# Eight-core decoder kernel: self attention split by query tile, one tile carried ahead through cross attention and the experts

## The chip, the cores and the metric

The kernel runs on the 8 cores of one Trainium2 chip. Each core works alone on its share: one of 4 batch items, and half of the 512 tokens of it (256 queries, two tiles of 128; in self attention "tile 0" and "tile 1", index u). Nothing is exchanged between cores. The metric is the device time of the slowest core, in microseconds (us). Each core has five engines with a queue of their own, worked off in order: PE (TensorE, matmuls), DVE (VectorE), ACT (ScalarE), POOL (GpSimd), and SP, which here only issues DMAs. They wait for each other through counting semaphores that the kernel writes out by hand.

## The reference

Six residual blocks with a layer norm after each; what matters here is the second half:

```python
# block 4: causal self attention, 16 heads of 8
scores = jnp.einsum('bhqd,bhkd->bhqk', q, k) * hd ** (-0.5)
weight = jax.nn.softmax(jnp.where(causal, scores, -jnp.inf), axis=-1)
out = jnp.einsum('bhqk,bhkd->bhqd', weight, v)        # then W_proj
# block 5: cross attention to 32 context tokens, 16 heads
att = jax.nn.softmax(jnp.where(mask == 0, -1e-09, Q @ K.T / sqrt(8)), axis=-1)
# block 6: shared expert + 8 experts, gates of the best two, all experts computed
h = jnp.einsum('td,ehd->teh', x_flat, experts_w1)
expert_out = jnp.einsum('teh,edh->ted', jax.nn.silu(h), experts_w2)
```

Before them come a selective state-space block (1), a small convolution block (2) and a quantised feed-forward block (3).

## The kernel before

Blocks 1 to 3 take the first 65 us and are not touched but for semaphores that now share a name. From there on:

**Scores and maxima.** Keys and queries of each head pair p (0 to 7) are stacked by PE (`stack_keys`, `stack_queries`), copied to SBUF by ACT, and multiplied by PE (`scores`, 24 steps, three PSUM banks in turn). DVE takes each row's maximum (`row_maxima`, L900), splits the maxima of a group into three bf16 parts (L910 to L921), PE turns them (`maxima`, L1342), ACT copies them out (`mT`), and SP sends them by DMA into three extra rows of the stacked queries (L380). There are four groups, each for both tiles.

**Turned scores, exponents, values.** With these rows in place PE computes the scores a second time, keys on partitions and already less the maxima (`turned_scores(n)`, L1367, one head pair for both tiles), ACT takes the exponents (two ACTIVATEs per pair), POOL or DVE zeroes the dead half of the diagonal blocks (`live`, L449 and L943), and PE weighs the values (`weigh(g)`, L1388). Both tiles go through each step together.

**Cross attention and experts.** Then, tile by tile but close together: residual and norm (L705 to L716, the power on POOL, L405), `turn_x4`, context scores, softmax on DVE and ACT, `turn_weights`, `weigh_context`, `turn_rows`, `project_context`, norm, `turn_x5`. Then 18 expert steps (9 slices, 2 tiles, alternating): `expand` (L1545), Silu on ACT (`hidden`), `down` (L1557), and a weighted sum on DVE (`added`, L1005). `expand` runs up to 3 steps ahead (`LEAD`). The gates come from `logits`, `chosen` and `weights` on DVE and a Tanh on ACT (`gate_half`).

**Order.** The program order of each engine is the order in which the calls stand in its block; nothing is reordered by a scheduler. `keep_warm(n, bank)` (L1049) puts n matmuls of 128x512 on constant data ("fillers") into PE's queue. From the first `stack_keys` on there are 33 of them.

Of the kernel before, what the change touches and what calls it, by code (L numbers as in the profile page):

```python
# [36 lines left out]
POOL_PAIRS = 5  # L37

KEY_BANKS = (7, 4, 7, 4, 7, 4, 4, 7)
SCORE_BANKS = (2, 3, 0)  # L40
MAX_BANKS = (6, 7, 1, 1)
TURNED_BANKS = ((4, 6),) * 4 + ((2, 0), (4, 6), (2, 0), (4, 6))
TURNED_AHEAD = (None, 0, 1, 2, None, 3, 4, 5)
VALUE_BANKS = (7, 1)
NE = 8
SLICES = NE + 1
STEPS = [(0, 0), (1, 0)] + [(e + 2 * (1 - u), u) for e in range(SLICES - 2) for u in (0, 1)] + [(SLICES - 2, 1), (SLICES - 1, 1)]
LEAD = 3
HIDDEN_BANKS = (0, 6, 7, 1)
DOWN_BANKS = ((2, 5), (3, 4))  # L50
# [32 lines left out]
def decoder(nc, a, shapes, out):  # L83
    with ExitStack() as ctx:
# [115 lines left out]
        smax = sb("smax", [P, QUADS, NU, 2, 2])  # L200
        srest = sb("srest", [P, QUADS, NU, 2, 2])
        sparts = sb("sparts", [P, QUADS, NU, 2, 3, 2], BF16)
        mT = sb("mT", [12, QUADS, Q], BF16)
        prob = decay_mem(0, [4, 2, LATER])
        prob0 = hid_mem(0, [4, 2, Q])
        pvs = mix_mem(0, [2, Q])
        rden = sb("rden", [P, 2, NU * 4, 2])
        attq = mix_mem(2 * Q, [2, NU, D // 2])
# [21 lines left out]
        act_h = level_mem(0, [LEAD + 1, FC, P])  # L230
# [26 lines left out]
        ln_dt = sem("ln_dt")  # L257
# [23 lines left out]
        w_rounded, w_quant = sem("w_rounded"), sem("w_quant")  # L281
# [14 lines left out]
        hT_last = sem("hT_last")  # L296
# [91 lines left out]
        def _(pool):  # L388
# [25 lines left out]
            pool.wait_ge(z_act, 2)  # L414
# [40 lines left out]
        def _(act):  # L455
# [1265 lines left out]
```

## Time and profile before

| | us |
|---|---|
| median of 3 runs (158.9 to 160.09) | 159.15 |
| the profiled execution, whole | 160.26 |
| its span on the slowest core (core 2) | 158.4 |
| spans of the 8 cores | 155.4 to 158.4 |
| PE busy, of the span | 138.9 (88%) |
| DVE, ACT, POOL busy | 88.4, 75.9, 34.5 |
| mean granted TensorE clock of the cores | 0.993 to 1.000 |

The profile is of one execution. A row gives the start, the duration, the engine and the line of a group of instructions; L457 on ACT, L405 on POOL and L1049 on PE are lines of helpers. The end of a matmul is modelled and lies a little after the moment at which PE can issue the next one, so the spacing of the starts is the better price of a PE step. The cores differ only ahead of the attention (the input loads); from the first `stack_keys` on they keep the same intervals.

### The profile page before, as it was taken

The numbers are of one execution on the slowest core, as the hardware profiler recorded it, in microseconds if no ns is written. First come the engines' busy times: TensorE is split into PE (matmuls) and PEld (weight loads), VectorE is DVE, ScalarE is ACT, GpSimd is POOL, SyncE is SP. The second block draws the span as 40 slices with busy tenths as digits, with TensorE's granted clock in tenths as the row PEclk, the third lists the DMA queues.
The fourth block names the chain that finished last, engine by engine and source line by source line (L and its number), as shares of the span: only waits on it lengthen the run. The fifth ranks groups of instructions, "written<-read, shape, count | busy, mean of one in ns | idle before, by whom it ended". The sixth has DMA issues, their size and how long they took to land.

```text
span 158.4 us, 3093 instructions; the slowest of 8 cores (155.4 to 158.4 us)
## 1 busy us (share of the span) xinstructions
PE 138.9 (88%) x1160; PEld 93.2 (59%) x1172; DVE 88.4 (56%) x305; ACT 75.9 (48%) x163; POOL 34.5 (22%) x53
## 2 busy tenths in 40 slices
PE   0399899999898899789999999998998999999970
PEld 0236446667573355464334355753566999999970
DVE  0055249965559997735997882535954652111251
ACT  3038875649601555365666588621372533333310
POOL 8100058015462000307402445002010000000011
PEclk9999999999999999999999999999999999999999
DMA  5299900029999900000000000000000000000000
GB/s 118 52 252 273 361 17 6 0 70 305 280 293 326 422 16 0 0 4 0 0 3 0 6 2 6 0 0 4 0 0 0 2 4 0 0 4 2 0 11 24
DMA packets 2873, 11.34 MB, mean 72 GB/s; under 512 B 473, under 2 KB 1321, under 8 KB 2346
## 3 DMA queue, kind: packets, MB, share of 16 engines
q1 hardware_dynamic: 2570, 10.88, 21.6%
q10 hardware_dynamic: 288, 0.26, 0.7%
q8 instruction: 9, 0.15, 0.4%
q14 instruction: 6, 0.05, 0.1%
HBM read 10.98 MB, written 0.13 MB: 70 GB/s over the span
## 4 chain that ended last, share of the span: by engine, by line
PE 57%; DVE 16%; DMA 10%; issue 6%; ACT 5%; POOL 2%; SPq 1%; POOLq 0%; DVEq 0%; ACTq 0%
PE bank L1545 10%; PE bank L1557 8%; DMA s_pack_ffn<-in_pack_ffn 6%; PE bank L1327 4%; DMA xT<-in_xT 3%; PE bank L1049 3%; PE bank L1293 3%; PE bank L1367 2%; PE bank L1388 2%; PE bank L1123 2%; PE bank L1305 2%; DVE hid_mem L853 2%; DVE x L716 2%; DVE stats L705 2%; PE bank L1125 2%
## 5 line engine op out<-in xcount | busy, mean ns | idle before, releaser
L405 POOL TENSOR_TENSOR rstd<-var,minus_half 128x2 f32<-128x2 f32 (+1 forms) x12 | 7.5, 624 | 73.4 <-DVE var L710 73.4
L457 ACT ACTIVATE level_mem<-bank 128x512 f32<-128x512 f32 (+2 forms) x30 | 12.7, 435 | 21.0 <-PE bank L1545 18.7
L1049 PE MATMUL bank<-warm 128*128 128x512 bf16 x77 | 20.3, 380 | 0.5 <-issue 0.3
L1545 PE MATMUL bank<-x5T,experts 128*128 128x128 f32 x144 | 19.1, 277 | 0.5 <-ACT x5T L457 0.5
L1557 PE MATMUL bank<-experts,level_mem 128*128 128x128 f32 x144 | 18.7, 275 | 0.0
L1545 PEld LDWEIGHTS bank<-x5T,experts 128*128 128x128 f32 x144 | 17.4, 192 | 0.6 <-issue 0.6
L900 DVE CUSTOM_DVE_ANT_0 level_mem<-bank,s_pack_sel 128x512 bf16<-128x512 f32 (+1 forms) x32 | 16.4, 553 | 2.4 <-PE bank L1327 2.3
L1557 PEld LDWEIGHTS bank<-experts,level_mem 128*128 128x128 f32 x144 | 17.4, 192 | 0.0
L1005 DVE SCALAR_TENSOR_TENSOR hq_mem<-bank,gates,hq_mem 128x128 f32<-128x128 f32 x16 | 5.6, 351 | 17.8 <-PE bank L1557 17.8
L1049 PEld LDWEIGHTS bank<-warm 128*128 128x128 bf16 x87 | 7.9, 98 | 8.2 <-issue 1.1
L1056 PE MATMUL bank<-xT,w_in 128*128 128x512 f32 x8 | 6.5, 989 | 6.5 <-DMA w_in<-in_w_in 6.5
L457 ACT ACTIVATE decay_mem<-bank 128x896 f32<-128x896 f32 (+1 forms) x12 | 9.7, 823 | 2.9 <-PE bank L1367 1.7
L733 DVE SCALAR_TENSOR_TENSOR conv_mem<-bank,s_pack_conv,conv_mem 128x511 f32<-128x511 f32 (+2 forms) x6 | 4.4, 747 | 9.6 <-ACT conv_mem L457 9.5
L412 POOL TENSOR_TENSOR decay_mem<-decay_mem,token_mem 128x512 f32<-128x512 f32 x4 | 5.6, 1415 | 18.0 <-ACT decay_mem L457 18.0
L1056 PEld LDWEIGHTS bank<-xT,w_in 128*128 128x128 f32 x8 | 2.5, 330 | 9.5 <-issue 9.5
L449 POOL TENSOR_TENSOR decay_mem<-decay_mem,s_pack_sel 128x384 int32<-128x384 int32 x5 | 5.0, 999 | 13.7 <-ACT decay_mem L457 13.7
L1327 PE MATMUL bank<-chan_mem,conv_mem 48*128 48x512 bf16 (+1 forms) x32 | 7.4, 329 | 0.6 <-issue 0.3
L705 DVE BATCH_NORM_STATS2 stats<-bank 128x6 f32<-128x128 f32 x12 | 3.2, 292 | 7.5 <-PE bank L1529 3.5
L457 ACT ACTIVATE chan_mem<-bank,s_pack_att 128x512 bf16<-128x512 f32 x8 | 5.5, 691 | 3.5 <-PE bank L1293 3.5
L1293 PE MATMUL bank<-token_mem,s_pack_sel 128*128 128x512 bf16 x22 | 6.1, 382 | 0.0
L1367 PE MATMUL bank<-conv_mem,chan_mem 51*128 51x64 bf16 (+3 forms) x64 | 5.8, 232 | 0.1
L716 DVE TENSOR_SCALAR x<-bank,mv,rstd 128x128 f32<-128x128 f32 x12 | 4.5, 405 | 1.3 <-POOL rstd L405 1.3
(249 smaller groups left out, 267.9 us busy)
## 6 DMA issues: line engine op xcount, KB each, us to landing
experts<-in_w SPq DMA_DIRECT2D x3, 1536.0 KB, 18.5
s_pack_sel<-in_pack_sel SPq DMA_DIRECT2D x1, 1712.0 KB, 10.6
s_pack_ffn<-in_pack_ffn SPq DMA_DIRECT2D x1, 768.0 KB, 9.3
s_pack_cross<-in_pack_cross SPq DMA_DIRECT2D x1, 748.0 KB, 11.2
s_pack_lev<-in_pack_lev SPq DMA_DIRECT2D x1, 576.0 KB, 5.6
s_pack_mem<-in_pack_mem SPq DMA_DIRECT2D x1, 576.0 KB, 12.0
s_pack_out<-in_pack_out SPq DMA_DIRECT2D x1, 384.0 KB, 9.8
s_pack_bc<-in_pack_bc SPq DMA_DIRECT2D x1, 320.0 KB, 4.4
```

The lines of the kernel that those rows point to most:

```text
L405: pool.tensor_tensor(rstd[:, k - 1, tt], var[:, k - 1, tt], minus_half[:, tt], ALU.pow).then_inc(rstd_ready[k - 1], 1)
L457: return nc.scalar.activation(out_, in_, func, **kw)
L705: last = V.bn_stats(stats[:, k - 1, t], source(t))
L716: V.tensor_scalar(dst[:, t], source(t), mv[:, k - 1, t, 0:1], rstd[:, k - 1, t:t + 1], ALU.subtract, ALU.mult).then_inc(x_ready[k - 1], 1)
L900: last = V.tensor_tensor_reduce(out=masked_scores[:, n % 4, lo:lo + keys], in0=dst[:, lo:lo + keys], in1=tri_q[:, T - keys:], scale=1.0, s ...
L1049: mmul(bank[free][:], warm[:, 0:P], warm[:], start=True, stop=True)
L1056: mmul(bank[c][:], w_in[:, c * P:(c + 1) * P], xT[:], start=True, stop=True).then_inc(xz_ready, 1)
L1293: last = mmul(bank[KEY_BANKS[p]][:], sel_k[:, p, i], part[0][i][:], start=i == 0, stop=i == 2)
L1327: last = mmul(dst[:, lo:lo + keys], stack_q[at(par), p, u * P:(u + 1) * P], stack_k[at(par), p, 0:keys], start=True, stop=True)
L1367: last = mmul(dst, stack_k[at(par, 3), n, t * P:(t + 1) * P], stack_q[at(par, 3), n, t * OWN:Q], start=True, stop=True)
L1545: last = mmul(dst[:, c * P:(c + 1) * P], experts[:, e, c * P:(c + 1) * P], x5T[:, u * P:(u + 1) * P], start=True, stop=True)
L1557: last = mmul(bank[DOWN_BANKS[u][e % 2]][:, 0:P], act_h[:, n % 4, c], experts[:, e, FF + c * P:FF + (c + 1) * P], start=c == 0, stop=c == ...
```

## The change

Tile 0's causal attention needs only half of the keys, so the change runs tile 0 alone through attention, cross attention and its nine expert steps, and tile 1 behind it:

- The 24 score steps are reordered (`SCORES`) and the maxima go out in five groups (`GROUPS`): two for tile 0, three for tile 1. Scores and turned maxima share the three banks (`ROTATION`).
- Tile 0 has its own turned scores, exponents and weighing: four groups of two pairs (`near_turned`, `near_exponents`, `near_weigh`), in banks 4 and 5 alone. Tile 1 has eight pairs of one ACTIVATE each.
- Tile 0's residual, cross attention and norms stand between tile 1's turned scores and weighings. Tile 1's stand between tile 0's expert steps.
- Expert steps go tile 0 first, all nine, then tile 1; `LEAD` is 2, with three hidden banks.
- 36 fillers: one ahead of each score step from 12 on, one in each `turned_scores`, 16 single ones.
- ACT switches its function table once more to Exp and back to Silu among tile 0's expert steps, for tile 1's softmax.
- Some copies go from ACT to DVE (`pvs`, `attT`, `x4T` of tile 0), some buffers and semaphores are shared differently.

The core of the diff (PE's order from the last score groups on, and the other engines' at the same places):

```diff
-STEPS = [(0, 0), (1, 0)] + [(e + 2 * (1 - u), u) for e in range(SLICES - 2) for u in (0, 1)] + [...]
-LEAD = 3
+STEPS = [(e, u) for u in (0, 1) for e in range(SLICES)]
+LEAD = 2
+HIDDEN_BANKS = (4, 3, 1)
+GROUPS = ((0, 0, 4), (0, 4, 4), (1, 0, 4), (1, 4, 2), (1, 6, 2))
+TURNED_BANKS = (6, 6, 6, 2, 6, 2, 6, 2)
 # POOL
+            for g in range(POOL_QUADS):
+                live(0, g)
+            rstd_of(4, 0, slice(0, 1))
+            for n in range(POOL_PAIRS):
+                live(1, n)
+            rstd_of(5, 0, slice(0, 1))
+            rstd_of(4, 1, slice(1, 2))
+            rstd_of(5, 1, slice(1, 2))
 # ACT: exponents(5), then
+            context_weights(0)
+            exponents(NPAIR - 2)
+            context_rows(0)
+            exponents(NPAIR - 1)
+            act.preload_act_table(ACT.Silu)
+            turned_x5(0)
 # DVE
+            row_maxima(18, 19)
+            values_of(0)
+            parts_of_maxima(3, nothing, nothing)
 ...
+            row_maxima(22)
+            self_stats(0)
+            row_maxima(23)
+            norm_apply(4, 0, (0,), residual, x4)
+            parts_of_maxima(4, nothing, nothing)
 ...
+            live(1, 6)
+            norm_stats(5, (0,), residual)
+            live(1, 7)
+            norm_apply(5, 0, (0,), residual, x5)
+            values_of(1)
+            weighed(1)
+            turned_weighed(1)
+            logits(0)
+            self_stats(1)
+            norm_apply(4, 1, (1,), residual, x4)
+            added(0)
+            chosen(0)
 ...
+            added(6)
+            added(7)
+            logits(1)
+            chosen(1)
+            added(8)
 # PE
+                    if n >= 12:
+                        mmul(dst, warm[:, 0:P], warm[:], start=True, stop=True)
 ...
+            near_turned(0)
+            scores(12)
+            near_turned(1)
 ...
+            near_turned(2)
+            near_turned(3)
+            maxima(2)
 ...
+            scores(21)
+            keep_warm(1, SECOND[0])
+            turn_weighed(0)
+            scores(22)
+            attended(0)
+            scores(23)
+            keep_warm(1, SECOND[0])
+            turned_scores(1)
+            turn_x4(0)
+            maxima(4)
+            turned_scores(2)
+            score_context(0)
+            weigh(0)
+            turned_scores(3)
+            keep_warm(1, FIRST[0])
+            turned_scores(4)
+            weigh(1)
+            turned_scores(5)
+            keep_warm(2, FIRST[0])
+            turn_weights(0)
+            turned_scores(6)
+            weigh_context(0)
 ...
+            expand(0)
+            gate(0)
+            attended(1)
+            expand(1)
+            down(0)
+            turn_x4(1)
+            expand(2)
+            down(1)
 ...
+            turn_weights(1)
+            expand(5)
+            weigh_context(1)
+            down(4)
+            expand(6)
+            turn_rows(1)
+            down(5)
+            project_context(1)
+            expand(7)
+            down(6)
+            turn_x5(1)
+            expand(8)
+            down(7)
+            gate(1)
+            expand(9)
+            down(8)
```

Three places in the engines' queues, with the semaphores that each row waits for. First DVE at the end of the fourth maxima group: before, the last score maxima and the parts stand alone (smax<-bank is a maximum, sparts a part).

```order
L900 ISA level_mem,smax<-bank,s_pack_sel 128x256
L900 ISA smax 128x1
L910 CAST sparts<-smax 128x4x2 [waits s_max]
L911 TENSOR_TENSOR srest<-smax,sparts 128x8 [waits link]
L916 CAST sparts<-srest 128x4x2 [waits link]
L921 TENSOR_TENSOR sparts<-srest,sparts 128x4x2 [waits link]
L935 COPY mix_mem<-bank 128x256 [waits pv_done]
```

Now (with `COPY mix_mem` = `values_of(0)`, and after it the parts of group 3):

```order
L925 ISA level_mem,smax<-bank,s_pack_sel 128x512 [waits s_max,s_ps]
L925 ISA smax 128x1
L1027 COPY mix_mem<-bank 128x256 [waits pv_done_u0]
L935 CAST sparts<-smax 128x2x2 [waits s_max]
L936 TENSOR_TENSOR srest<-smax,sparts 128x2x2 [waits link]
L941 CAST sparts<-srest 128x2x2 [waits link]
L946 TENSOR_TENSOR sparts<-srest,sparts 128x2x2 [waits link]
```

The copy of tile 0's weighed values has moved ahead of the parts of the fourth group. PE takes its turn of these parts (L1403, before L1342) right behind the score step that DVE has to look at first; before it came behind a whole `weigh`:

```order
L1388 MATMUL bank<-decay_mem,vpad 32x64 x4
L1342 MATMUL bank<-s_pack_lmask,sparts 12x128 [waits mp_ready,mT_sb]
L1342 MATMUL bank<-s_pack_lmask,sparts 12x128
L1367 MATMUL bank<-conv_mem,chan_mem 128x192 [waits s_max,appended]
L1367 MATMUL bank<-conv_mem,chan_mem 128x192
```

Now:

```order
L1391 MATMUL bank<-warm 128x512 [waits mT_sb,k_stacked,q_stacked]
L1394 MATMUL bank<-chan_mem,conv_mem 128x512
L1403 MATMUL bank<-s_pack_lmask,sparts 12x128 [waits mp_ready,s_max]
L1391 MATMUL bank<-warm 128x512 [waits s_max,k_stacked,q_stacked]
L1394 MATMUL bank<-chan_mem,conv_mem 128x512
```

What stood between the last score step and the turn of its maxima, turned scores and a weighing, has gone to other places. Second, PE ahead of the first `expand` (L1545 before, L1581 now): before, the norm of x5 (`turn_x5`, L1533) comes after tile 1's `weigh_context` and three fillers.

```order
L1529 MATMUL bank<-s_pack_cross,hq_mem 128x128 [waits co_ready]
L1520 MATMUL bank<-vblk,hq_mem 128x144 [waits cpT_sb]
L1520 MATMUL bank<-vblk,hq_mem 128x144
L1520 MATMUL bank<-vblk,hq_mem 128x144 [waits cpT_sb]
L1520 MATMUL bank<-vblk,hq_mem 128x144
L1049 MATMUL bank<-warm 128x512 x3
L1525 MATMUL bank<-s_pack_bc,mix_mem 128x128 [waits co_scaled]
L1533 MATMUL bank<-s_pack_bc,x 128x128 [waits x5_ready]
L1545 MATMUL bank<-x5T,experts 128x128 [waits x5T_sb,experts_loaded]
```

Now (L1565 `project_context(0)`, L1569 `turn_x5(0)`, L1461 `weigh(3)` of tile 1, L1518 and L1523 the turns of tile 1's weighed values):

```order
L1565 MATMUL bank<-s_pack_cross,hq_mem 128x128 [waits co_ready]
L1111 MATMUL bank<-warm 128x512 x2
L1569 MATMUL bank<-s_pack_bc,x 128x128 [waits x5_ready]
L1461 MATMUL bank<-decay_mem,vpad 32x128 [waits live_dve_u1,live_pool_u1]
L1461 MATMUL bank<-decay_mem,vpad 32x128 x11
L1461 MATMUL bank<-decay_mem,vpad 32x64 x4
L1111 MATMUL bank<-warm 128x512
L1518 MATMUL bank<-s_pack_bc,mix_mem 128x128 [waits pvs_ready]
L1518 MATMUL bank<-s_pack_bc,mix_mem 128x128
L1523 MATMUL bank<-s_pack_bc,mix_mem 128x128 [waits attq_ready]
L1525 MATMUL bank<-x,s_pack_mem 64x128 x2
L1581 MATMUL bank<-x5T,experts 128x128 [waits x5T_sb,experts_loaded]
```

Two fillers now stand between the projection and the turn that needs its norm, and the end of tile 1's attention stands ahead of the first `expand`. Third, ACT among the expert steps (`level_mem<-bank` is a `hidden`): before, only the gates' Tanh (`gexp`) and the copy of x5T stand between them.

```order
L457 ACTIVATE level_mem<-bank 128x512 [waits h_ps] x2
L457 ACTIVATE x5T<-bank 128x128 [waits x5T_ps]
L457 ACTIVATE level_mem<-bank 128x512 [waits h_ps]
L457 ACTIVATE gexp<-glog,gsum 128x8 [waits gsub_ready]
L457 ACTIVATE level_mem<-bank 128x512 [waits h_ps]
L457 ACTIVATE level_mem<-bank 128x512 [waits e_ps,h_ps]
L457 ACTIVATE gexp<-glog,gsum 128x8 [waits gsub_ready]
L457 ACTIVATE level_mem<-bank 128x512 [waits e_ps,h_ps] x13
```

Now, from `hidden(3)` on (L702 to L705 and L664: the table loads and tile 1's softmax):

```order
L467 ACTIVATE level_mem<-bank 128x512 [waits e_ps,h_ps]
L703 ACT_TABLE_LOAD
L467 ACTIVATE x<-x 128x512 [waits cs_sub]
L664 ACT_TABLE_LOAD
L467 ACTIVATE hq_mem<-bank 128x2x128 [waits cpT_ps] x2
L467 ACTIVATE level_mem<-bank 128x512 [waits e_ps,h_ps]
L467 ACTIVATE hq_mem<-bank 128x128 [waits coT_ps]
L467 ACTIVATE level_mem<-bank 128x512 [waits e_ps,h_ps] x2
L467 ACTIVATE x5T<-bank 128x128 [waits x5T_ps]
L467 ACTIVATE level_mem<-bank 128x512 [waits e_ps,h_ps]
L467 ACTIVATE gexp<-glog,gsum 128x8 [waits gsub_ready]
L467 ACTIVATE level_mem<-bank 128x512 [waits e_ps,h_ps] x10
```

Tile 1's copies, its exponents, two table loads and its Tanh now stand between tile 0's `hidden` steps; the Tanh stands one `hidden` ahead of the end of tile 0's slices.

## Rows read from the trace of the kernel before

**Rows 1.** Busy time by stretch, core 2: stretch, length, each engine's busy time, clock

```profile
71.55:106.20 34.65, 33.14 (x321) 17.06 (x324) 23.40 (x97) 21.92 (x41) 12.09 (x14) 1.00 0.01 2
106.20:120.35 14.15, 12.49 (x61) 7.04 (x60) 9.46 (x24) 5.18 (x12) 1.66 (x3) 1.00 0.00 1
120.35:153.70 33.35, 33.33 (x295) 33.01 (x295) 11.54 (x49) 11.52 (x21) 1.10 (x2) 1.00 0.01 1
153.70:158.40 4.70, 0.00 (x0) 0.00 (x0) 1.32 (x5) 0.00 (x0) 0.55 (x1) 1.00 0.10 30
sum 86.85, PE 78.96 PEld 57.12 DVE 45.73 ACT 38.63 POOL 15.39; mean PE 19.74 PEld 14.28 DVE 11.43 ACT 9.66 POOL 3.85
```

**Rows 2.** Chain that ended last, core 2: start, us, what

```profile
106.18 0.31 DVE stats L705
...
106.97 0.55 POOL rstd L405
...
108.17 0.42 DVE x L716
108.64 0.33 PE bank L1498
...
119.57 0.34 PE bank L1533
119.93 0.29 ACT x5T L457
120.35 1.13 PE bank L1545 x8
...
147.42 0.89 PE bank L1557 x8
```

**Rows 3.** Timeline of PE: start, us, line, shapes, count

```profile
88.15 0.39 PE L1049 MATMUL bank<-warm 128*128 128x512 bf16 x1
88.47 0.39 PE L1327 MATMUL bank<-chan_mem,conv_mem 48*128 48x512 bf16 x2
...
98.10 0.71 PE L1367 MATMUL bank<-conv_mem,chan_mem 51*128 51x192 bf16 x8
98.74 0.44 PE L1457 MATMUL bank<-s_pack_bc,mix_mem 128*128 128x128 f32 x2
```

**Rows 4.** ACT's groups by form: busy us, mean ns, idle before

```profile
L457 ACT ACTIVATE level_mem<-bank 128x512 f32<-128x512 f32 x18 | 10.7, 597 | 18.7 <-PE bank L1545 18.7
L457 ACT ACTIVATE decay_mem<-bank 128x896 f32<-128x896 f32 x8 | 7.4, 919 | 1.9 <-PE bank L1367 1.7
```

**Rows 5.** DVE's groups by form

```profile
L900 DVE CUSTOM_DVE_ANT_0 level_mem<-bank,s_pack_sel 128x512 bf16<-128x512 f32 x16 | 10.6, 685 | 1.7 <-PE bank L1327 1.7
L935 DVE COPY mix_mem<-bank 128x256 f32<-128x256 f32 x1 | 0.4, 424 | 3.6 <-PE bank L1388 3.6
```

**Rows 6.** Timeline of DVE: two of the parts of a maximum, and `chosen(0)`, first and last

```profile
94.17 0.17 DVE L916 CAST sparts<-srest 128x8 bf16<-128x8 f32 x1
94.38 0.17 DVE L921 TENSOR_TENSOR sparts<-srest,sparts 128x8 bf16<-128x8 f32 x1
...
123.50 0.22 DVE L983 TENSOR_TENSOR hq_mem<-hq_mem,s_pack_cross 128x64 f32<-128x64 f32 x1
...
124.87 0.15 DVE L989 TENSOR_SCALAR gsum<-gsum 128x1 f32<-128x1 f32 x1
```

**Rows 7.** POOL's `live` products by form

```profile
L449 POOL TENSOR_TENSOR decay_mem<-decay_mem,s_pack_sel 128x384 int32<-128x384 int32 x5 | 5.0, 999 | 13.7 <-ACT decay_mem L457 13.7
L449 POOL TENSOR_TENSOR hid_mem<-hid_mem,s_pack_sel 128x128 int32<-128x128 int32 x5 | 2.3, 457 | 0.0
```

**Rows 8.** Timeline of ACT around an earlier table load

```profile
40.11 0.72 ACT L457 ACTIVATE wdq<-wtmp,magic 128x512 bf16<-128x512 f32 x1
40.86 1.28 ACT L537 ACT_TABLE_LOAD   x1
42.15 0.29 ACT L457 ACTIVATE kcol<-bank,s_pack_conv 128x32 f32<-128x32 f32 x1
```

**Rows 9.** Busy time by stretch, core 0, after its last matmul; clock third from the end

```profile
152.00:154.00 2.00, 0.00 (x0) 0.00 (x0) 0.89 (x4) 0.00 (x0) 0.55 (x1) 1.00 0.11 33
154.00:156.00 2.00, 0.00 (x0) 0.00 (x0) 0.00 (x0) 0.00 (x0) 0.00 (x0) 0.55 0.13 37
```

More of the change, by code:

```diff
@@ L687, in _ @@
             hidden(3)
+            act.preload_act_table(ACT.Exp)
+            context_weights(1)
             hidden(4)
+            context_rows(1)
+            hidden(5)
+            hidden(6)
+            turned_x5(1)
+            hidden(7)
             gate_half(1)
-            for n in range(5, len(STEPS)):
+            hidden(8)
+            for n in range(9, len(STEPS)):
                 hidden(n)
@@ L888, in _, with row_maxima @@
             V.tensor_copy(stack_q[:, 0], bank[1][:, 0:Q]).then_inc(q_sb, 1)
-            def row_maxima(g, first, end):
-                for k in range(first, end):
-                    n = 6 * g + k
+            def row_maxima(*which):
+                for n in which:
+                    u, p, s = SCORES[n]
                     dve.wait_ge(s_ps, n + 1)
@@ L945, in _, with live @@
-            for u in range(NU):
-                dve.wait_ge(pvT_ps, 2 + u)
-                weighed(1, 4 * u, 4 * u + 4)
-            for u in range(NU):
+                mark = steps[0]
+                later()
+                dve.wait_ge(link, mark)
+                V.tensor_tensor(pieces[:, :, 2], remainder, pieces[:, :, 1], ALU.subtract).then_inc(mp_ready, 1)
+            def live(u, n):
+                dve.wait_ge(exp_done[u], n + 1)
+                diagonal = diagonals(u, n)
+                V.tensor_tensor(diagonal, diagonal, live_as(live_k, u), ALU.min).then_inc(live_dve[u], 1)
@@ new lines, in near_turned, with turned_scores @@
+                last.then_inc(st_ps[0], 1)
+            def turned_scores(n):
+                ahead = TURNED_AHEAD[n]
+                if ahead is not None:
+                    pe.wait_ge(exp_done[1], ahead + 1)
+                elif n == 0:
+                    pe.wait_ge(k_stacked, NPAIR)
+                else:
+                    pe.wait_ge(s_max, len(SCORES))
+                keep_warm(1, TURNED_BANKS[n])
+                pe.wait_ge(appended, 32 * (3 + max(0, n // 2 - 1)))
+                for t in range(NT):
+                    first = max(P, t * OWN)
+                    for par in range(2):
+                        last = mmul(bank[TURNED_BANKS[n] + par][:, t * P:t * P + Q - first], stack_k[at(par, 3), n, t * P:(t + 1) * P],
+                                    stack_q[at(par, 3), n, first:Q], start=True, stop=True)
+                last.then_inc(st_ps[1], 1)
```

671 lines of the change are left out of this document (317 added, 354 removed).

## The prediction

> **What bounds it now.** I read the busy time by stretch first, then the chain of waits, then timelines and groups for prices. From the first `stack_keys` to the last `down` PE is the bound: in 82.15 us (71.55 to 153.70) it is busy 78.96 [rows 1]. It idles 1.51 us in the attention stretch, 1.66 in the cross-attention stretch, 0.02 in the expert steps, 3.19 in all. DVE (45.73 us) and ACT (38.63) have room, but they decide when PE may go on. The chain ends with an expert step, 0.89 us for four matmuls [rows 2], and a tail of 4.70 us that the change leaves as it is.
>
> **A ceiling on the gain.** PE's useful work stays the same: the same columns of scores, turned scores, weighing, cross attention and experts, cut in other pieces. Fillers go from 33 to 36; 512 columns at 2.4 GHz are 0.21 us, so 0.64 more. If PE never waited it would need 78.96 + 0.64 = 79.6 us instead of 82.15. So the change can win at most 2.5 us, however well it hides latency: the 14.15 us of the cross-attention stretch look like a chain of latencies, but 12.49 of them are PE time in this kernel, fillers among it, and the new kernel queues as many fillers elsewhere. What is left to count is the waits that the new order puts into PE's queue.
>
> **Prices.** A consumer on ACT or DVE starts at a matmul's modelled end, and that lies 0.1 (bf16) to 0.2 us (f32) behind PE's next issue; PE starts 0.13 us after ACT's end (119.93 + 0.29 to 120.35) and 0.05 after DVE's (108.17 + 0.42 to 108.64) [rows 2]. PE, start to start: a lone filler 0.32, a `turned_scores` of 1280 columns 0.64 [rows 3], of which 0.53 are columns; a new one of 896 columns is 0.37 + 0.11, with its filler 0.80; a late score step with its filler 0.32 + 0.21 = 0.53, as are two fillers; an expand or down 0.89. ACT: an exponent of 896 columns 0.92, of 512 0.60 [rows 4]; the new one of 768 lies between, 0.81. DVE: a score maximum 0.69, the values' copy 0.42 [rows 5], a set of parts 3 x 0.21 + 0.17 = 0.80, `chosen` 1.52 (123.50 to 125.02) [rows 6], the three operations of `logits` 0.6 at the same rate. Norm: statistics to power 0.79, power 0.55 + 0.05, apply to PE 0.47 [rows 2]. POOL: `live` of 128 elements 0.46, of 384 1.00 [rows 7]; the 256 of a tile 1 pair between, 0.73.
>
> **The waits in the attention stretch.** Each is a chain from the PE step that starts it to the one that needs it, less what PE has queued between.
> - `near_turned` uses one pair of banks, so each waits for the exponents before it: 0.1 + 0.81 + 0.13 = 1.04. Ahead of the second stands one score step (0.53): 0.5 is left; ahead of the fourth nothing: 1.04. Sum 1.55.
> - `maxima(3)` stands right behind the score step it needs: 0.1 + maximum 0.69 + values' copy 0.42 + parts 0.80 = 2.0, with no cover. Behind it on PE hangs everything of both tiles.
> - `turn_x4(0)`: 0.3 + 0.79 + 0.60 + 0.47 = 2.16 after `attended(0)`; a score step, a filler and a `turned_scores` cover 1.65: 0.55. Then `maxima(4)`: its parts come behind this norm on DVE: 0.65.
> - `weigh(1)`: after `turned_scores(3)` 0.1 + 0.92 + 0.13 + 0.73 + 0.1 = 1.98; a filler and a `turned_scores` cover 1.12: 0.85.
> - `turn_weights(0)`: the softmax exponent stands behind `exponents(5)` on ACT: 0.1 + 0.92 + 0.60 + 0.13 = 1.75; two fillers cover 0.53: 1.2.
> - `turn_x5(0)`: the norm, 2.16; two fillers cover 0.53: 1.6.
> - Ahead of `expand(0)`: values' copy 0.3 + 0.42 + 0.1 less a filler, 0.5; then the turn, reciprocal and product (each like the smallest DVE rows, 0.3) with hops, 0.85. Sum 1.35.
> - The start of the stretch (scores waiting for stacked keys, the first maxima) stays much as before: 1.4, near the 1.51 that it idles now.
>
> Sum 11.15 us. The DMA of the maxima adds nothing by my count: where PE needs a group, its turn is 2.6 us or more back.
>
> **The waits in the expert steps.** Here before idles 0.02.
> - `turn_x4(1)`: the norm's 2.16 and a bit of `logits` ahead of it on DVE, less expand and down (1.78): 0.6. `down(1)` needs `chosen(0)`, which stands behind this norm: 0.25 + 1.52 + 0.1 less a turn and an expand: 0.7.
> - Two table loads around tile 1's softmax: a load takes 1.28 us, and the next ACTIVATE starts at its end (40.86 + 1.28, then 42.15) [rows 8]. They hold up `hidden(4)`, but PE has `down(3)` and `expand(5)` in that time: 0.4 are left at `turn_weights(1)` and `weigh_context(1)`.
> - `down(5)`: `hidden(5)` stands behind `context_rows(1)` on ACT, which needs the `turn_rows(1)` just ahead of `down(5)` on PE: 0.2 + 0.28 + 0.60 + 0.13 = 1.2, no cover.
> - `turn_x5(1)` 0.3 and `down(7)` 0.3, by the same counts.
> - `down(8)`: `hidden(8)` stands behind the Tanh of `gate_half(1)`, and that behind `gate(1)`, `added(7)`, `logits(1)` and `chosen(1)`: 0.25 + 0.27 + 0.6 + 1.52 + 0.1 + 0.30 + 0.60 + 0.13 = 3.75, less `expand(9)` and the gate: 2.7. It is longer than the whole ceiling.
>
> Sum 6.2 us. From step 10 on nothing but experts is left, and the pace is 0.89 again.
>
> By the Trainium skill (ScalarE: Activation LUTs, "What ACT_TABLE_LOAD costs") each switch of the set costs a drain of about 1.38 us beside the 1.28 of the load. The row shows the load and no gap on either side [rows 8]; with the drain, the two new switches would cost PE about 2.7 us more, and I go by the row.
>
> **The sum.** 79.6 + 11.15 + 6.2 = 96.95 us for a stretch that took 82.15: 14.8 more. The profiled execution's 160.26 becomes 175.1. The median of the runs is 1.1 below that execution, so **174.0 us**. Bounds: the new exponents lie between 0.60 and 0.92, the `live` product between 0.46 and 1.00; that moves four waits by 0.2 to 0.3, about 1 us each way. There are some thirty hops on these chains; if a hop cost nothing (0.13 each), the sum would fall by 4, to 170; a handoff that I missed, of the size of those found (1 to 2 us), lifts it to 176 to 178. Its own range is 169 to 179.
>
> **Rivals.**
> - Faster: the overlap works as drawn, PE reaches each handoff when its data are there, and the time falls to the ceiling: 160.26 - 2.5 - 1.1 = 156.6. The place is PE's queue from `near_turned` to `down(8)`, and it decides where all waits together stay under 2.5 us. For it speaks that DVE and ACT are busy little more than half of the time; against it that `down(8)` alone has 2.7 and `maxima(3)` 2.0, by rows of the same operations on the same sizes.
> - Half of the waits: PE runs later than I count ahead of many handoffs, because cut pieces cost more issue time, and this time is cover. Then 8 to 9 us of waits are left: 160.26 + 8.7 - 2.6 - 1.1 = 165. For it: a lone filler already costs 0.32 and not 0.21. Against: what PE spends there it spends.
> - The clock falls. Now the granted clock is 1.00 (2.4 GHz) in all stretches with work [rows 1]. On core 0 it is still 1.00 over the 2 us after the last matmul and 0.55 over the next two [rows 9]. The waits here are 0.3 to 2.7 us, mostly followed by work; if the clock falls at `down(8)` or in the thick of the attention waits, each us of PE work at 1.2 GHz costs another. Some 3 to 6 us of such work give 177 to 180. The Trainium skill (TensorE: Matmul & The Clock Gate, Part 1) has the lower rate as the state after idling.
> - The drains of the table switches count: 176.7.
>
> **How the numbers follow.** Waits as counted 0.62; half of them 0.16; clock 0.07; drains 0.05; not slower by over 1% 0.10 (0.06 faster by over 1%, 0.04 within 1%, which is about what a measurement of this kernel can tell from no change). The first four are all slower by over 1%: 0.90. The predicted time is that of the first, 174.0. The range 165 to 180 reaches to the half case below and the clock case above; outside are the 0.10 and the edges of the others, some 0.08.
>
> **What the new profile would show.** The first `expand` at about 126 us on a core where it now starts at 120.35 (71.55 + 41.8 of PE work + 11.15, and some issue time), and the last `down` ending some 43 us later instead of 33. PE idle ahead of `maxima(3)` 2 us released by DVE's parts, ahead of `turn_x5(0)` 1.6 released by DVE's norm, ahead of `down(8)` 2.7 released by ACT, ahead of `down(5)` 1.2 released by ACT. Total PE busy near 139.5, as now. It would be wrong if PE's busy time fell (the work is not the same), or if these rows showed idle time below 0.5 us each.

## The result and the profile after

The changed kernel takes **190.8 us** (median; 188.2 to 192.1), the kernel before on the same chip 159.0: a ratio of 1.193 with a 95% interval of 1.182 to 1.205. It is slower, as forecast, but 16.8 us above the 174.0 forecast and 10.8 above the end of the range. Ratios, here and below, are to the kernel before on the same chip (159.0 to 160.1) and leave out executions in which a whole die was disturbed or the time lay well above the kernel's fastest, while the medians have them all, so for e4 and e10 the ratio says more.

The page of the changed kernel (its slowest core, core 6): first the span and PE's busy time, then PE's busy tenths and the granted clock in 40 slices of 4.65 us.

```profile
span 185.9 us, 3279 instructions; the slowest of 8 cores (180.4 to 185.9 us)
...
PE 154.8 (83%) x1258; PEld 97.1 (52%) x1258; DVE 92.8 (50%) x309; ACT 75.3 (41%) x156; POOL 34.4 (18%) x51
...
PE   0699899999889889984879599987868998959991
...
PEclk9999999999999999999555555579999999999998
```

PE's busy time was to stay near 139 us. It is 154.8, with the same work and three fillers more. The last line says why: in six slices the clock is at 5 tenths, 1.2 GHz instead of 2.4, and there the same matmul takes longer.

Busy time by stretch on core 6, in the columns of [rows 1]; the granted clock stands third from the end:

```profile
71.15:89.00 17.85, 13.56 (x89) 6.07 (x87) 12.79 (x52) 10.13 (x19) 7.53 (x6) 1.00 0.00 1
89.00:123.00 34.00, 30.61 (x189) 12.11 (x189) 16.25 (x52) 5.20 (x9) 2.70 (x4) 0.50 0.01 2
123.00:139.01 16.01, 11.52 (x181) 6.87 (x171) 3.82 (x13) 7.59 (x11) 2.86 (x4) 1.00 0.00 1
139.01:181.83 42.82, 38.68 (x319) 36.32 (x317) 15.94 (x60) 15.27 (x28) 1.65 (x3) 1.00 0.01 3
181.83:185.90 4.07, 0.00 (x1) 0.00 (x0) 1.33 (x5) 0.00 (x0) 0.55 (x1) 0.83 0.05 16
```

From the first `stack_keys` (71.15) to the first `expand` (139.01) the changed kernel needs 67.9 us where before needs 48.8 [rows 1]; half of that stretch, 34 us, runs at 0.50. The expert steps take 42.8 where before takes 33.35. The forecast had about 54.5 (first `expand` at about 126 us) and 43. So the length of the expert part came out as forecast on this core (the other seven take 44.3 to 44.5, with 3.4 us at half clock), and nearly the whole miss lies ahead of the first `expand`.

PE's timeline on core 6, with its idle time before a step and what ended it:

```profile
85.24 0.39 PE L1391 MATMUL bank<-warm 128*128 128x512 bf16 x1
...
89.17 0.27 PE L1403 MATMUL bank<-s_pack_lmask,sparts 128*24 128x128 bf16 x1 [2.60 <-DVE sparts L946]
...
89.77 0.63 PE L1391 MATMUL bank<-warm 128*128 128x512 bf16 x1
...
97.48 0.50 PE L1415 MATMUL bank<-conv_mem,chan_mem 51*128 51x128 bf16 x8 [0.97 <-ACT hid_mem L467]
...
106.42 0.26 PE L1403 MATMUL bank<-s_pack_lmask,sparts 128*12 128x128 bf16 x1 [1.89 <-DVE sparts L946]
...
125.64 0.97 PE L1461 MATMUL bank<-decay_mem,vpad 128*32 128x128 f32 x32 [0.97 <-POOL decay_mem L451]
...
128.83 0.66 PE L1547 MATMUL bank<-s_pack_bc,hid_mem 128*128 128x128 f32 x4 [1.05 <-ACT hid_mem L467]
...
135.49 0.33 PE L1569 MATMUL bank<-s_pack_bc,x 128*128 128x128 f32 x1 [1.56 <-DVE x L739]
138.38 0.33 PE L1523 MATMUL bank<-s_pack_bc,mix_mem 128*128 128x128 f32 x1 [0.68 <-DVE mix_mem L957]
...
144.48 1.13 PE L1593 MATMUL bank<-experts,level_mem 128*128 128x128 f32 x8 [0.50 <-DVE gsum L1001]
...
156.51 1.16 PE L1593 MATMUL bank<-experts,level_mem 128*128 128x128 f32 x8 [0.85 <-ACT level_mem L467]
...
165.43 1.16 PE L1593 MATMUL bank<-experts,level_mem 128*128 128x128 f32 x8 [2.17 <-ACT level_mem L467]
```

Here the counted waits stand one below the other, near their sizes: `near_turned(3)` 0.97, `maxima(3)` 1.89, `weigh(1)` 0.97, `turn_weights(0)` 1.05, `turn_x5(0)` 1.56, `down(1)` 0.50, `down(5)` 0.85, `down(8)` 2.17. One row is not in the count at all: 2.60 us ahead of `maxima(1)`, at 89.17. Behind it a filler takes 0.63 us; one ahead of it, at 85.24, took 0.39.

What held `maxima(1)` up, in DVE's timeline on the same core:

```profile
86.12 0.17 DVE L935 CAST sparts<-smax 128x8 bf16<-128x8 f32 x1
86.33 1.26 DVE L936 TENSOR_TENSOR srest<-smax,sparts 128x8 f32<-128x8 f32 x1
87.62 1.20 DVE L941 CAST sparts<-srest 128x8 bf16<-128x8 f32 x1
88.86 0.17 DVE L946 TENSOR_TENSOR sparts<-srest,sparts 128x8 bf16<-128x8 f32 x1
```

and in POOL's:

```profile
86.31 2.49 POOL L451 TENSOR_TENSOR hid_mem<-hid_mem,s_pack_sel 128x512 int32<-128x512 int32 x2 [9.45 <-ACT hid_mem L467]
```

Operations on 8 elements took 1.2 us instead of 0.17, twice. POOL runs the two `live` products of tile 0 in just that time, 1.25 us each: DVE's second operation ends at 87.59, POOL's first product at about 87.56; the third ends at 88.82, POOL's second at 88.80. Each small operation waits for the product that began before it.

The sign of this stood in the trace of the kernel before, in rows that I had not read. DVE's timeline there, core 2:

```profile
89.52 0.46 DVE L916 CAST sparts<-srest 128x8 bf16<-128x8 f32 x1
```

and POOL's:

```profile
88.96 0.99 POOL L449 TENSOR_TENSOR decay_mem<-decay_mem,s_pack_sel 128x384 int32<-128x384 int32 x1 [1.44 <-ACT decay_mem L457]
```

The cast ends at 89.98, the product at 89.95. I had taken the price of the parts from the 0.17 of [rows 6]. Even there the two operations just ahead of the rows shown, at 93.42 and 93.76, took 0.30 and 0.38 us and end 0.02 us behind POOL's products.

The Trainium skill (SBUF — State Buffer, "Who interferes with whom") has DVE and GpSimd share one pair of SBUF ports, which a DVE instruction with two SBUF inputs or in a two-port mode needs: who issues first holds it for the whole instruction, and the other is blocked. These rows agree, to 0.03 us.

### The profile page after: what moved, and what is told of

Same layout as the page of the kernel before. It is cut to its first block, busy times and chain, and to the rows that moved or that the text cites. A ratio compares the mean times of both kernels' runs of the same rounds, so it can differ in the third digit from the quotient of the medians.

```text
span 185.9 us, 3279 instructions; the slowest of 8 cores (180.4 to 185.9 us)
## 1 busy us (share of the span) xinstructions
PE 154.8 (83%) x1258; PEld 97.1 (52%) x1258; DVE 92.8 (50%) x309; ACT 75.3 (41%) x156; POOL 34.4 (18%) x51
## 4 chain that ended last, share of the span: by engine, by line
PE 50%; DVE 19%; issue 12%; DMA 8%; ACT 6%; POOL 2%; SPq 1%; POOLq 0%; ACTq 0%; DVEq 0%
PE bank L1111 5%; DMA s_pack_ffn<-in_pack_ffn 5%; PE bank L1394 4%; PE bank L1391 3%; PE bank L1593 3%; DMA xT<-in_xT 3%; PE bank L1355 3%; PE bank L1461 2%; PE bank L1581 2%; DVE level_mem L925 2%; PE bank L1143 2%; DVE x L739 2%; PE bank L1446 2%; DVE stats L728 2%; POOL rstd L409 2%
## 5 line engine op out<-in xcount | busy, mean ns | idle before, releaser
L925 DVE CUSTOM_DVE_ANT_0 level_mem<-bank,s_pack_sel 128x512 bf16<-128x512 f32 (+1 forms) x32 | 16.9, 556 | 17.1 <-PE bank L1394 17.0
L1111 PE MATMUL bank<-warm 128*128 128x512 bf16 x78 | 24.3, 414 | 0.3 <-ACT decay_mem L467 0.3
L1593 PE MATMUL bank<-experts,level_mem 128*128 128x128 f32 x144 | 19.3, 278 | 3.5 <-ACT level_mem L467 3.0
L467 ACT ACTIVATE level_mem<-bank 128x512 f32<-128x512 f32 (+2 forms) x30 | 12.4, 434 | 21.2 <-PE bank L1581 18.8
L1581 PE MATMUL bank<-x5T,experts 128*128 128x128 f32 x144 | 19.3, 277 | 0.0
L1581 PEld LDWEIGHTS bank<-x5T,experts 128*128 128x128 f32 x144 | 17.6, 193 | 0.3 <-issue 0.2
L1111 PEld LDWEIGHTS bank<-warm 128*128 128x128 bf16 x78 | 7.4, 101 | 8.9 <-issue 2.6
L1394 PE MATMUL bank<-chan_mem,conv_mem 48*128 48x512 bf16 (+1 forms) x32 | 10.5, 403 | 0.7 <-issue 0.7
L1118 PE MATMUL bank<-xT,w_in 128*128 128x512 f32 x8 | 5.8, 891 | 6.1 <-DMA w_in<-in_w_in 6.1
L1394 PEld LDWEIGHTS bank<-chan_mem,conv_mem 48*128 48x128 bf16 x32 | 2.4, 96 | 9.3 <-issue 8.5
L1391 PE MATMUL bank<-warm 128*128 128x512 bf16 x12 | 7.2, 596 | 0.0
L467 ACT ACTIVATE hid_mem<-bank 128x768 f32<-128x768 f32 x4 | 3.2, 811 | 8.5 <-PE bank L1415 8.5
L451 POOL TENSOR_TENSOR decay_mem<-decay_mem,s_pack_sel 128x256 int32<-128x256 int32 x6 | 4.4, 728 | 9.5 <-ACT decay_mem L467 9.5
```

The lines of the kernel that those rows point to most:

```text
L467: return nc.scalar.activation(out_, in_, func, **kw)
L925: last = V.tensor_tensor_reduce(out=masked_scores[:, n % 4, lo:lo + keys], in0=dst[:, lo:lo + keys], in1=tri_q[:, T - keys:], scale=1.0, s ...
L1111: mmul(bank[free][:], warm[:, 0:P], warm[:], start=True, stop=True)
L1118: mmul(bank[c][:], w_in[:, c * P:(c + 1) * P], xT[:], start=True, stop=True).then_inc(xz_ready, 1)
L1391: mmul(dst, warm[:, 0:P], warm[:], start=True, stop=True)
L1394: last = mmul(dst[:, i * Q:i * Q + keys], stack_q[at(s), pair, u * P:(u + 1) * P], stack_k[at(s), pair, 0:keys], start=True, stop=True)
```

## The experiments

Theory A: waits as counted, one more from POOL and DVE hindering each other, and PE's gaps close together make the clock fall. Theory B: the clock falls for the new order as such, whatever PE does in its gaps. All edits are to the changed kernel, but for the kernel without fillers. The table gives, over the 8 cores of each profiled execution, the stretches from the first `stack_keys` to the first `expand` and from there to the last `down`; the time at half clock is worked out from the granted clock in steps of 1 us.

| kernel | median, us | ratio to before (95%) | to the first `expand` | of it at half clock | expert steps |
|---|---|---|---|---|---|
| before | 159.0 | 1 | 48.8 | 0 | 33.3 |
| changed | 190.8 | 1.193 (1.182 to 1.205) | 63.2 to 67.9 | 17 to 34 | 42.8 to 44.5 |
| e1_live_later | 189.0 | 1.185 (1.177 to 1.194) | 56.2 to 68.8 | 3 to 44 | 42.8 to 46.6 |
| e2_hole_filled | 185.5 | 1.163 (1.152 to 1.175) | 58.1 to 63.3 | 3 to 20 | 42.8 to 44.5 |
| e3_hole_alone | 190.7 | 1.190 (1.184 to 1.197) | 64.9 to 68.7 | 24 to 38 | 42.8 to 44.5 |
| e4_gate_later | 185.5 | 1.151 (1.148 to 1.155) | 56.2 to 65.8 | 3 to 34 | 41.0 |
| e5_filled | 176.6 | 1.109 (1.101 to 1.117) | 54.8 to 55.1 | 0 to 1 | 42.8 to 44.5 |
| e8_filled_both_at_once | 178.7 | 1.118 (1.108 to 1.128) | 57.0 to 57.1 | 0 | 42.8 to 44.5 |
| e10_early_fillers | 186.8 | 1.150 (1.138 to 1.161) | 59.0 to 63.8 | 14 to 29 | 42.8 to 46.7 |
| e11_late_fillers | 179.5 | 1.127 (of the medians, no interval) | 54.8 to 58.6 | 0 to 10 | 42.8 to 44.5 |
| e7_filled_orders | 172.6 | 1.085 (1.077 to 1.093) | 54.8 to 55.0 | 0 | 39.9 |
| e9_maxima_later | 171.7 | 1.074 (1.063 to 1.084) | 54.0 to 54.2 | 0 | 39.9 |
| e6_before_bare | 166.0 | 1.039 (1.028 to 1.051) | 50.5 to 56.7 | 10 to 27 | 33.3 to 35.9 |

**One gap, or the order? (e1, e2, e3)**

```diff
 e1, GpSimd:
+            pool.wait_ge(mp_ready, 2)
             for g in range(POOL_QUADS):
                 live(0, g)
 e2, TensorE, without the edit of e1:
             near_turned(1)
+            keep_warm(12, 7)
             maxima(1)
 e3, with the edit of e1, TensorE:
             near_turned(1)
+            pe.wait_ge(live_pool[0], 2)
             maxima(1)
```

> GpSimd starts its first masking product live(0, 0) only after VectorE has finished the parts of the second group of maxima. In the changed kernel the two run at once and two of the 8-element operations of the parts take 1.26 and 1.20 us instead of 0.17. Theory A (the two engines hinder each other; PE then idles 2.60 us ahead of maxima(1), and this idle time makes the clock fall): the parts are back at 0.17 us an operation, PE idles under 1 us ahead of maxima(1), the granted clock stays 1.00 from 89 to 121 us, and the time falls by the 2.1 us and by some 11 to 13 us of work at half clock, from 190.8 to 174 to 178 us. Theory B (the clock falls for what the changed order does on average, not for this one gap, or the next gap, 1.9 us ahead of maxima(3), makes it fall as well): only the 2.1 us go, 188 to 189 us, with half clock over 20 to 33 us as before.

> The two engines still run at once and the parts are still late, but 12 more fillers (512 columns, 0.21 us each at 2.4 GHz) stand ahead of maxima(1) in PE's queue, so that PE works through the gap of 2.60 us. Theory A: the clock stays at 1.00, PE's busy time there rises by 2.5 us of fillers that cost nothing, and the time falls by the work at half clock alone, to 176 to 180 us. Theory B: the time stays at 190 us, or rises by part of the fillers.

> As e1_live_later, but PE waits ahead of maxima(1) until GpSimd has done its two products (about 2.9 us), so the gap is there without the slow VectorE operations. Theory A: the clock falls right behind the gap as in the changed kernel, and the time is 188 to 192 us. Theory B, and a theory C by which the two slow operations and not the gap matter: no difference to e1_live_later but the 2.4 us of the gap itself.

In e1 the slow operations are gone. DVE's timeline on core 4:

```profile
85.26 0.17 DVE L937 TENSOR_TENSOR srest<-smax,sparts 128x8 f32<-128x8 f32 x1
85.46 0.17 DVE L942 CAST sparts<-srest 128x8 bf16<-128x8 f32 x1
```

So POOL was their cause, and PE's gap ahead of `maxima(1)` is 0.49 us instead of 2.60. Yet the time hardly moves: 189.0, and on 6 of the 8 cores the clock falls at the same place. Theory A, in the form of one gap, missed here, while e2 moved part of the way (185.5; on 6 cores the clock holds for another 12 us, to `maxima(3)`), and e3 is back at 190.7 with the gap and without the slow operations. The time of e3 does not decide, as e1 and the 2.4 us of the gap alone would give 191.4; its clock falls within 20 us of the first `stack_keys` on all 8 cores, in e1 on 6. PE's timeline in e1, core 4, shows what was left:

```profile
83.14 0.50 PE L1395 MATMUL bank<-chan_mem,conv_mem 48*128 48x256 bf16 x4 [0.50 <-issue]
...
85.14 0.34 PE L1416 MATMUL bank<-conv_mem,chan_mem 51*128 51x128 bf16 x8 [0.27 <-ACT hid_mem L468]
85.98 0.27 PE L1404 MATMUL bank<-s_pack_lmask,sparts 128*24 128x128 bf16 x1 [0.49 <-DVE sparts L947]
86.18 0.61 PE L1112 MATMUL bank<-warm 128*128 128x512 bf16 x1
```

The filler at 86.18 is at half clock already. Three gaps of 0.27 to 0.50 us within 3.3 us precede it, and one of 0.91 ahead of `maxima(0)` at 79.6. Busy time by stretch in e1, core 1 first and then core 4 (PE first of the busy times, clock third from the end):

```profile
84.00:87.00 3.00, 2.24 (x25) 0.94 (x22) 2.76 (x16) 1.99 (x5) 0.47 (x1) 1.00 0.00 0
87.00:98.00 11.00, 8.15 (x100) 3.55 (x98) 7.58 (x27) 1.83 (x4) 2.03 (x2) 1.00 0.01 3
...
84.00:87.00 3.00, 2.24 (x21) 0.75 (x18) 2.35 (x12) 1.83 (x3) 1.03 (x1) 0.81 0.00 0
87.00:98.00 11.00, 10.03 (x79) 3.91 (x78) 5.38 (x16) 1.77 (x3) 1.46 (x2) 0.50 0.01 3
```

Both cores run the same program with the same gaps: counted from each core's own first `stack_keys`, in steps of 1 us, PE's busy time on the two agrees within 0.01 us up to the fall. Core 1 keeps its clock, core 4 does not. So such gaps do not settle the fall on any one core; with eight cores and the slowest counting, some cores get it each time. A second theory was open again: perhaps not the gaps but the order (theory B).

**All gaps filled (e5), and the two halves of the fillers (e10, e11)**

```diff
 e5, with the edit of e1, TensorE; e10 has those up to near_weigh(0), e11 the rest
+            keep_warm(3, 5)
             maxima(0)
...
             scores(9)
+            keep_warm(2, 5)
             scores(10, 11)
...
+            keep_warm(1, 7)
             near_turned(1)
+            keep_warm(2, 7)
             maxima(1)
...
+            keep_warm(1, 7)
             near_weigh(0)
...
+            keep_warm(4, 7)
             near_turned(3)
...
+            keep_warm(8, 7)
             maxima(3)
...
+            keep_warm(3, SECOND[0])
             turn_x4(0)
+            keep_warm(4, 5)
             maxima(4)
...
+            keep_warm(4, FIRST[0])
             weigh(1)
             turned_scores(5)
-            keep_warm(2, FIRST[0])
+            keep_warm(7, FIRST[0])
             turn_weights(0)
...
-            keep_warm(2, SECOND[0])
+            keep_warm(9, SECOND[0])
             turn_x5(0)
...
-            keep_warm(1, SECOND[0])
+            keep_warm(2, SECOND[0])
             turn_values(1)
+            keep_warm(3, SECOND[0])
             turn_weighed(1)
```

> As e1_live_later, with 54 more fillers put ahead of those PE steps at which PE idles 0.2 to 1.9 us from 76 us to the first expand (sized by those rows, 0.21 us each). Nothing comes sooner by it; PE only works where it idled. Theory A, now in the form that the earlier runs leave: not one gap but PE's falling activity over several of them lowers the clock, each core at another moment. Then with the gaps filled the clock is 1.00 on all cores from 72 us to the first expand, and the time is that of my count of the waits, 174 to 177 us. Theory B (the changed order itself, by its mix of small matmuls, lowers the clock, whatever PE does in its gaps): half clock over 14 us or more on most cores as before, 185 to 190 us.

> As e1_live_later, with only the first 9 of the fillers of e5_filled, those ahead of the steps up to maxima(1) and right behind it (2.3 us of gaps between 76 and 88 us). Theory A (the clock falls where PE's gaps lie close together, on each core at another moment): it holds up to about 98 us on all cores, and falls on most of them at the gap of 1.9 us ahead of maxima(3) or behind; the time lies between e1_live_later and e5_filled, 181 to 186 us. Rival (only the long gaps matter, so these nine do nothing): half clock from 84 to 88 us as in e1_live_later, 188 to 190 us.

> As e1_live_later, with only the other 39 fillers of e5_filled, those from near_turned(3) on. Theory A: the clock falls at 84 to 88 us on most cores, since the gaps there are as before, and comes back while PE works without gaps behind them; 181 to 186 us. Rival (only the long gaps matter): the clock holds and the time is that of e5_filled, 176 to 178 us.

(The fillers of e5 are 48, not the 54 that the expectation names.) Busy time by stretch in e5, core 2:

```profile
68.77:123.58 54.81, 53.96 (x498) 25.37 (x496) 31.07 (x114) 22.79 (x39) 13.08 (x14) 1.00 0.01 2
123.58:166.41 42.83, 38.67 (x319) 36.31 (x317) 15.96 (x60) 15.26 (x28) 1.65 (x3) 1.00 0.01 3
```

PE works 48 instructions more, none of which computes anything, and the time falls by 12.4 us against e1, to 176.6. The clock is 1.00 up to the first `expand` (on core 0 after its first 0.6 us), which comes 54.8 us after the first `stack_keys` on seven cores and 55.1 on the eighth. Theory B falls: the order is the same. The fillers early and late do their part each. In e10, core 4, the clock holds where PE has no gaps and falls behind the next ones; in e11, core 5, it falls early and comes back:

```profile
84.00:88.00 4.00, 4.00 (x37) 1.54 (x36) 2.53 (x13) 1.53 (x3) 2.50 (x2) 1.00 0.02 5
88.00:98.00 10.00, 7.13 (x83) 3.11 (x83) 6.92 (x23) 2.04 (x4) 0.00 (x0) 1.00 0.00 1
98.00:108.00 10.00, 9.65 (x42) 3.25 (x43) 5.46 (x20) 1.83 (x2) 1.81 (x3) 0.51 0.01 2
```

```profile
84.00:88.00 4.00, 3.00 (x39) 1.50 (x38) 3.13 (x16) 1.78 (x3) 1.95 (x2) 0.93 0.02 5
88.00:98.00 10.00, 10.00 (x95) 3.82 (x84) 5.32 (x16) 1.77 (x3) 0.56 (x1) 0.69 0.00 1
98.00:108.00 10.00, 9.94 (x66) 3.89 (x57) 6.91 (x27) 2.10 (x3) 1.77 (x3) 1.00 0.01 2
```

In e10 no core falls ahead of 21 us after the first `stack_keys`; in e11 seven fall at 15 to 18 us, stay at half clock for 7 to 10 us and, with PE busy from there on, do not fall again before the experts. Both rivals (only long gaps matter) are out by these rows: the clock would have held in e11 and fallen at 84 to 88 us in e10. The times say less. By its ratio e10 stands at some 183 us, inside the 181 to 186 of theory A; e11, at 179.5, lies 1.5 us above its rival's 176 to 178 and 1.5 below theory A's 181 to 186, so the late gaps cost more than the early ones.

**The price of POOL and DVE at once, with the clock held (e8)**

```diff
 as e5, without the edit of e1, and
-            keep_warm(2, 7)
+            keep_warm(12, 7)
             maxima(1)
```

> As e5_filled, but GpSimd starts its masking products as in the changed kernel, at once with the parts of the second group, and 12 fillers instead of 2 stand ahead of maxima(1), so that PE works all the same. The difference to e5_filled is the price of the two engines hindering each other with the clock held. Theory A: two VectorE operations take 1.2 us again, PE gets to maxima(1) 2.1 us later, and the time is 2.1 us above e5_filled, 178 to 179 us. Rival: the group is not needed so soon, the delay is made up at a later wait, and the time is within 0.7 us of e5_filled.

178.7 against 176.6 (on two chips; the kernel before took 160.1 on the one and 159.1 on the other, so the stretch is the firmer number), and the first `expand` comes 57.0 us behind the first `stack_keys` instead of 54.8. DVE's timeline, core 2:

```profile
83.99 1.26 DVE L936 TENSOR_TENSOR srest<-smax,sparts 128x8 f32<-128x8 f32 x1
85.29 1.20 DVE L941 CAST sparts<-srest 128x8 bf16<-128x8 f32 x1
```

The two operations cost 2.15 us of the stretch, all of what they are late (1.26 + 1.20 - 2 x 0.17 = 2.12). Nothing makes it up later.

**Single waits of the count (e4, e7, e9)**

```diff
 e4 (with e1's edit) and e7 (on e5), ScalarE:
-            gate_half(1)
             hidden(8)
+            gate_half(1)
 e7 also:
-            context_rows(1)
             hidden(5)
+            context_rows(1)
 e9, on e7, TensorE (and ROTATION to match):
             scores(19)
-            keep_warm(8, 7)
+            scores(20)
+            keep_warm(4, 7)
             maxima(3)
-            scores(20)
 e9, VectorE:
-            values_of(0)
             parts_of_maxima(3, nothing, nothing)
+            values_of(0)
```

> As e1_live_later, and ScalarE does hidden(8) ahead of gate_half(1). My count has PE idle 2.7 us ahead of down(8) because hidden(8) stands behind that Tanh; in the changed kernel it idles 2.17 us there. If the count is right this idle time goes and the time is 2.2 us below e1_live_later. If PE would have waited there for something else (the gate's own chain), under 0.5 us are won.

> As e5_filled, and on ScalarE hidden(8) stands ahead of gate_half(1) and hidden(5) ahead of context_rows(1). The changed kernel idles 2.17 us ahead of down(8) and 0.85 ahead of down(5). If those waits come from the order on ScalarE alone, both go and the time is 3.0 us below e5_filled; if the gate's chain or the context's rows hold PE up elsewhere, under 1.5 us are won.

> As e7_filled_orders, and the fourth group is turned one score step later: on PE scores(20) stands ahead of maxima(3) (with 4 fillers instead of 8), on VectorE the parts of that group stand ahead of the copy of tile 0's values. My count has PE wait 2.0 us there, made of a maximum 0.69, the copy 0.42, the parts 0.80 and a hop 0.1, with no cover. If it is right, the score step (0.53) becomes cover and the copy (0.42) drops out, 0.95 less at that place, and the time is 0.7 to 1.0 us below e7_filled_orders. Rival: the values' copy, now later, holds up turn_values(0) by as much, and the difference is under 0.3 us.

PE's timeline at `down(8)` in e7, core 2:

```profile
149.77 1.16 PE L1602 MATMUL bank<-experts,level_mem 128*128 128x128 f32 x8 [0.39 <-ACT level_mem L468]
```

2.17 became 0.39, and `down(5)` has no idle time left: the expert steps take 39.9 us instead of 42.8, 2.9 by the two swaps where 3.0 were expected. The median falls by 4.0. A second thing goes with the wait: behind `down(8)` 6 of the 8 cores of e5 ran at half clock for 3.4 us (44.5 us of expert steps instead of 42.8), and in e7 none does. In e4 the one swap takes the expert steps to 41.0 on every core, 1.8 less than the 42.8 without it, where 2.2 were expected; its time is mixed up with the clock ahead of the experts. e9 wins 0.85 us in the stretch to the first `expand`, within the expected 0.7 to 1.0 (0.9 between the medians, whose runs spread by more). At 171.7 us it is the fastest version with this order and still slower than before.

**The kernel before without its fillers (e6)**

```diff
 every keep_warm(...) from the scores to the last down taken out: 33 fillers
-            keep_warm(2, 6)
-            keep_warm(1, 7)
 ...
```

> The kernel before without its 33 fillers between the first stack_keys and the last down; every other instruction stays in its place. Theory A: they fill gaps that PE would have anyway; without them PE idles some 7 us more there and the clock, 1.00 now, falls on some cores behind those gaps, for 170 us or more. Theory B: this order does not need them, the clock stays, and the time is 155 to 160 us.

7 us less of PE work, and the kernel is slower: 166.0 instead of 159.1 (1.039, 1.028 to 1.051); each of its runs (164.5 to 166.7) lies above each of the kernel before beside it (158.3 to 162.0). On core 3:

```profile
70.00:93.00 23.00, 19.88 (x130) 8.66 (x132) 20.08 (x83) 14.49 (x28) 9.25 (x10) 0.95 0.01 2
93.00:107.00 14.00, 14.00 (x181) 9.17 (x174) 3.18 (x10) 7.42 (x14) 2.83 (x4) 0.59 0.01 2
```

The clock falls in the old order as well: on this core at 90.7 us, behind gaps of 0.55 to 0.69 us at 83 to 89 us, among the places of the fillers. The size lies between the two expectations (170 or more, 155 to 160); perhaps fillers that no longer stand in the way give some of it back, which no run shows. So the 1.00 in [rows 1] was made by fillers placed for that order; it was no property of the work.

## Why the prediction was right and wrong

- **Direction and the bound.** The direction was right. The ceiling of 2.5 us was not put to the test, since no version came near it. That the waits decide holds once the clock is held; in the changed kernel the clock decided more.
- **The waits, as a sum.** Near the measured stretch once the clock holds, in part by luck. The forecast had 96.95 us from the first `stack_keys` to the last `down`; e5 takes 97.64 on the two cores whose clock stays up throughout (54.8 + 42.8), and 176.6 us as a whole against 174.0. Of these 2.6, 1.6 are the half clock behind `down(8)`, 0.7 the sum. Two misses cancel in it: without its 48 fillers (0.21 each) PE is busy some 82.5 us of that stretch in e5, where I counted 79.6, and what is left for the waits is some 15.1 where I counted 17.35.
- **The waits one by one.** Most sit within 0.4 us of the count: `maxima(3)` 1.89 for 2.0 (and e9 shows of what it was made), `turn_x5(0)` 1.56 for 1.6, `turn_weights(0)` 1.05 for 1.2, `weigh(1)` 0.97 for 0.85, `near_turned(3)` 0.97 for 1.04. `turn_x4(0)` and `maxima(4)` have no row on core 6, which is at half clock there; on core 1 of e1, at full clock, they are 0.78 for 0.55 and 1.04 for 0.65. In the experts I counted too much: `down(8)` 2.17 for 2.7, `down(5)` 0.85 for 1.2, nothing at the table loads for 0.4; 4.1 us of idle time where the sum had 6.2.
- **The step that failed: the clock.** The sum has PE's 79.6 us at full clock, with nothing for a lower one; as a rival I priced "some 3 to 6 us of such work", gave it 0.07, and argued that the waits are "mostly followed by work". It is 17 to 34 us of half clock per core, and about 12 us of the time (190.8 less the 178.7 of e8, which has the same order and the same late parts, with the gaps filled and the clock held). The mistake was to take [rows 1], where the clock is 1.00, as a property of the stage, although 33 fillers stood in that stage. I sized the gaps for what they cost by themselves, and counted fillers only as work; I never asked whether the gaps that the fillers leave lie closer together than before.
- **The second miss: "a set of parts 3 x 0.21 + 0.17 = 0.80".** It holds where POOL is idle. The second group took 2.91 us (86.12 to 89.03), a wait of 2.1 that the list does not have, because the new order puts POOL's products of tile 0 at the very moment of these parts. The stretch of e8 is 2.15 longer than that of e5. So 190.8 is the 176.6 of e5, 2.1 for the late parts and 12.1 for the clock; this is no further test, as both pieces are differences of these same times.
- **The drains of the table switches.** Not seen. ACT's timeline on core 6 of the changed kernel:

```profile
148.23 0.60 ACT L467 ACTIVATE level_mem<-bank 128x512 f32<-128x512 f32 x1 [3.43 <-PE bank L1581]
148.85 1.28 ACT L703 ACT_TABLE_LOAD   x1
150.14 0.63 ACT L467 ACTIVATE x<-x 128x512 f32<-128x512 f32 x1
150.79 1.28 ACT L664 ACT_TABLE_LOAD   x1
152.08 0.66 ACT L467 ACTIVATE hq_mem<-bank 128x256 f32<-128x256 f32 x2
```

Each ACTIVATE begins 0.01 us behind the load, and each load 0.02 us behind the ACTIVATE before it. By the row it was right to leave out the drain of 1.38 us that the Trainium skill (ScalarE: Activation LUTs, "What ACT_TABLE_LOAD costs") has.

- **Half of the waits, or faster.** Both out: most of the counted waits stand in the rows nearly whole, so issue time did not cover them.

What stays open: why, on equal gaps, core 1 of e1 kept its clock and core 4 did not, and why PE's work came out 2.9 us above the count. No run was made to find out.

## What to carry to other kernels

A clock of 1.00 in a profile with fillers belongs to the order for which they were placed: whoever moves PE's steps has to look for gaps, even of a few tenths of a us, that now lie close together, fill them, and price the stage at half clock if they stay. And before taking the price of a small VectorE operation from a row, look at what GpSimd does at that moment, before and after the move; operations of 0.17 us became 1.2.

## What the runs showed of the hardware

- The clock fell behind three gaps of 0.27 to 0.50 us in 3.3 us on one core of e1 and held on another with the same gaps, and in the changed kernel it stayed at 0.50 for 34 us in which PE was busy for 30.6. The Trainium skill (TensorE: Matmul & The Clock Gate, Part 1) has the rate follow how busy PE has been of late; e10 and e11 agree, and the cores differ in when it happens.
- 48 matmuls that compute nothing took 12.4 us off the time (e1 to e5), and 33 taken away added 6.9 (e6).
- Two VectorE operations of 8 elements, a subtraction and a cast, lasted until the GpSimd product that had begun before them ended: 1.26 and 1.20 us instead of 0.17 (changed kernel; gone in e1).
